# Second attention, first unit: row maxima among the last latent chunk's steps, loads between piece stores, combines ahead of the pieces

**Profiler page.** One profiled execution on the slowest core, in us unless ns is written; L12 is line 12 of the kernel. 1 busy time (PEld: TensorE's weight loads), 2 busy tenths in 40 slices (PEclk: granted clock), 3 DMA queues, 4 the chain that ended last, 5 costly groups with the idle time before them and its releaser, 6 DMA issues. The chain is left out here.

```text
span 1056.0 us, 15928 instructions
## 1 busy us (share of the span) xinstructions
PE 853.3 (81%) x5260; PEld 500.2 (47%) x5260; DVE 652.2 (62%) x1645; ACT 506.1 (48%) x789; POOL 370.3 (35%) x437
## 2 busy tenths in 40 slices
PE   4757989999989776897389999999987579998800
PEld 2424433333546655554134444444453468988700
DVE  2486456777437477758498888888634644345523
ACT  1232235666654287524205666666655146665500
POOL 7682500000003364565402222222213765055165
PEclk9889858999978889997769999999998789999955
DMA  4113852342404134223904876666202989799653
GB/s 140 24 61 65 170 94 40 48 70 41 131 1 155 53 116 131 66 85 91 178 30 61 161 160 147 143 142 126 66 2 72 391 258 315 240 294 279 205 156 104
DMA packets 133104, 134.90 MB, mean 128 GB/s; under 512 B 13936, under 2 KB 116512, under 8 KB 131872
## 3 DMA queue, kind: packets, MB, share of 16 engines
q1 hardware_dynamic: 123920, 107.66, 40.3%
q0 software_dynamic: 9104, 26.23, 8.5%
HBM read 73.92 MB, written 65.82 MB: 132 GB/s over the span
## 5 line engine op out<-in xcount | busy, mean ns | idle before, releaser
L1313 ACT ACTIVATE arena<-ps 128x1024 f32<-128x1024 f32 (+5 forms) x288 | 241.0, 881 | 188.2 <-PE ps L1597 186.8
L1636 PE MATMUL ps<-ks,arena 96*128 96x307 bf16 (+4 forms) x640 | 189.2, 344 | 26.5 <-DVEq L1231 20.0
L1597 PE MATMUL ps<-arena,ks 97*128 97x512 bf16 (+5 forms) x576 | 156.2, 356 | 3.2 <-DMA arena<-mT 2.5
L909 DVE TENSOR_REDUCE mA<-ps 128x1 f32<-128x512 f32 (+3 forms) x216 | 134.9, 664 | 21.4 <-PE ps L1641 12.4
L1614 PE MATMUL ps<-arena 128*32 128x512 f32 (+5 forms) x1152 | 138.9, 555 | 1.9 <-ACT arena L1313 0.6
L1636 PEld LDWEIGHTS ps<-ks,arena 96*128 96x128 bf16 x640 | 58.2, 100 | 158.0 <-issue 67.9
L909 DVE TENSOR_REDUCE mbf<-ps 128x1 bf16<-128x307 f32 x256 | 104.1, 470 | 28.7 <-PE ps L1636 28.0
L1243 DVE COPY tail<-wbig 128x512 f32 x128 | 56.5, 441 | 80.3 <-issue 50.8
L850 POOL DMA_INDIRECT oN<-sorted_y,wk_sb x64 | 61.5, 961 | 95.3 <-DMA sorted_y<-tail 65.6
L736 POOL TENSOR_TENSOR post<-eps 128x1 f32<-128x1 f32 x64 | 12.3, 193 | 214.7 <-ACT arena L1313 214.7
L1597 PEld LDWEIGHTS ps<-arena,ks 97*128 97x128 bf16 (+2 forms) x576 | 59.4, 113 | 35.8 <-ACT arena L1313 8.9
(11 more groups left out here) (225 smaller groups left out, 1427.2 us busy)
## 6 DMA issues: line engine op xcount, KB each, us to landing
ks<-sorted_x SPq DMA_DIRECT2D x64, 256.0 KB, 4.0
sorted_y<-tail SPq DMA_DIRECT2D x64, 256.0 KB, 3.2
sorted_x<-wk_sb SPq DMA_DIRECT2D x10, 1280.0 KB, 8.7
arena<-q_parts SPq DMA_DIRECT2D x96, 128.0 KB, 5.1
wbig<-in_e_w SPq DMA_DIRECT2D x8, 1024.0 KB, 16.3
q_parts<-arena SPq DMA_DIRECT2D x16, 384.0 KB, 2.5
ks<-k_parts SPq DMA_DIRECT2D x48, 128.0 KB, 7.7
sorted_x<-wk_sb SPq DMA_DIRECT2D x2, 1792.0 KB, 11.7
```

What stands on the lines that cost most here:

```text
L909: nc.vector.tensor_reduce(o, ps[:, bank, 0:per * w].rearrange("p (j k) -> p j k", j=per), AX.X, ALU.max).then_inc(free[bank], 1)
L1313: nc.scalar.activation(pT[0:n, g % 2, 2 * pair:2 * pair + 2, 0:w], ps[0:n, 2 * pair:2 * pair + 2, 0:w], ACT.Exp).then_inc(p_in[layer], 1)
L1597: mm = pe.matmul(ps[0:n, 2 * pair + j, 0:w], ks[0:QROWS + 1, a, hd, c * chunk:c * chunk + n], qs[0:QROWS + 1, a, hd, qh * QW + q0:qh * QW ...
L1636: mm = pe.matmul(ps[:, bank, j * w:(j + 1) * w], qs[0:QROWS, a, hd + j, qt * P:(qt + 1) * P], ks[0:QROWS, a, hd + j, k0:k0 + w], start=(j ...
```

**Old kernel.**

- median of 3 runs: 1055.83 us (1051.48 to 1066.31)
- the profiled execution, its own time: 1057.8 us
- its span in the trace: 1056.0 us
- mean granted TensorE clock: 0.885 of full speed
- busy: PE, DVE, ACT, POOL: 853.3, 652.2, 506.1, 370.3 us

**Task.**

```python
h = h + ffn0(layernorm(h))          # 8 experts, top 2, plus a shared expert
x = layernorm(h)
q = x @ wq_lat @ wq_heads           # latent width 64
k = x @ wk_lat @ wk_heads
v = x @ wv_lat @ wv_heads
att = softmax(where(causal, q @ k.T / 4, -inf))   # per head
h = h + (att @ v) @ w_proj + b_proj
h = h + ffn1(layernorm(h))          # 32 experts, top 4
```

**Patch.**

`("max", 0, i)` leaves the second attention's list and becomes `("fmax", i)` in `middle()`, four after each of the last chunk's steps from the first piece on and the rest behind the last. The combines and statistics of batch 1 are listed ahead of the first chunk's pieces. On SyncE's queue the third chunk's first two stores precede the loads of units 0 and 1, which are issued in groups of 3, 3, 2, 2, 1 and 1 (two loads each) between the other six stores.

```diff
--- before.py
+++ after.py
@@ -112,7 +112,7 @@
 
 
 RINGED = ("max", "maxrow", "turn", "xot", "xpr", "xtr", "xgate", "xrank", "xeid",
-          "sup", "sdn", "pt", "pu", "pd", "ytr", "lat", "pc", "vv")
+          "sup", "sdn", "pt", "pu", "pd", "ytr", "lat", "pc", "vv", "fmax")
 RING, WIDE = (4, 5, 7), (4, 5, 7, 0, 1, 2, 3, 6)
 
 
@@ -175,11 +175,19 @@
             out += r1[5:] + [("xrow", 1)]
         elif 0 <= qq - NQ0 - 3 < 8:
             out.append(("comb", 0, qq - NQ0 - 3))
-    out += norm_steps(0) + shared[2][:up] + shared[3][:up] + lat[0][:2] + shared[2][up:] + lat[0][2:4] + shared[3][up:]
-    for t in range(8):
-        out += lat[0][t + 4:t + 5] + [("comb", 1, t)]
-    out += lat[0][12:] + lat[1][:4] + norm_steps(1) + lat[1][4:]
-    return out + lat[2] + lat[3]
+    out += norm_steps(0) + shared[2][:up] + shared[3][:up] + lat[0][:2] + shared[2][up:]
+    stats, last = [norm_steps(1)[2 * c:2 * c + 2] for c in range(2)], norm_steps(1)[4:]
+    for c in range(2):
+        for half in range(2):
+            out += [("comb", 1, 4 * c + 2 * half + i) for i in range(2)] + stats[c][half:half + 1]
+        if c == 0:
+            out += lat[0][2:4] + shared[3][up:]
+    out += lat[0][4:] + last + lat[1] + lat[2]
+    firsts = [("fmax", i) for i in range(Plan(1).nm)]
+    out += lat[3][:4]
+    for n, s in enumerate(lat[3][4:]):
+        out += [s] + firsts[4 * n:4 * n + 4]
+    return out + firsts[4 * len(lat[3][4:]):]
 
 
 def weave(seq, at, gap, steps):
@@ -214,11 +222,11 @@
         _, bank, use = self.where[step]
         return bank, use + 1
 
-    def last_maxes(self, v):
+    def last_maxes(self, v, kind, nm):
 
         last = {}
-        for i in range(self.plan.nm):
-            bank, n = self.bank_uses(("max", v, i))
+        for i in range(nm):
+            bank, n = self.bank_uses(("max", v, i) if kind == "max" else (kind, i))
             last[bank] = n
         return last.items()
 
@@ -449,6 +457,7 @@
         NFIRST, NCONST = 2, 7
         PLANS = [Plan(0), Plan(1)]
         seq1 = PLANS[1].sequence()
+        seq1 = [s for s in seq1 if s[:2] != ("max", 0)]
         seq1 = weave(seq1, seq1.index(("scores", NU - 1, 0, 0)), 1, project_steps(0) + route_steps(0))
         seq0 = PLANS[0].sequence()
         seq0 = weave(seq0, seq0.index(("scores", NU - 1, 0, 0)), 1, project_steps(0))
@@ -509,20 +518,23 @@
                                      rows_[u, :, :, 0:w])\
                           .then_inc(qk_in[layer][a], 16)
 
+            def load_group(u, r):
+
+                for src, dst, sel_ in ((qd, qs, QPART), (kd, ks, KPART)):
+                    rows_ = src[sel_[r]].rearrange("b (g j r) t -> (b g) r j t", g=G4, j=G4)
+                    sp.dma_start(dst[16 * r:16 * r + 16, u, :, :], rows_[u]).then_inc(qk_in[1][u], 16)
+
             def pieces_stored(n):
 
                 for a in range(NPS):
                     sp.wait_ge(pc_out[a], 16 * ((n - a + NPS - 1) // NPS))
 
-            def first_loads(layer, n):
+            def first_loads(n):
 
                 pieces_stored(n)
-                if layer == 0:
-                    sp.wait_ge(dve_left, 1)
-                else:
-                    sp.wait_ge(mx_mm[0], STEPS[0].where[("sdn", NQ - 1, 1)][0] + 1)
-                load(layer, 0, 0)
-                load(layer, 1, 1)
+                sp.wait_ge(dve_left, 1)
+                load(0, 0, 0)
+                load(0, 1, 1)
 
             def clear_rows(i):
 
@@ -557,7 +569,7 @@
                 return (qd, b, i // 2, (i % 2) * QW, QW) if i < 4 else (kd, b, i - 4, 0, TOPK)
 
             store_pieces(0, NPC0 // B, q0, 0)
-            first_loads(0, NPC0 // B)
+            first_loads(NPC0 // B)
             store_pieces(NPC0 // B, NPC0 // B, q0, 0)
             pieces_stored(NPC0)
             attention_dma(0)
@@ -612,8 +624,13 @@
                 return (qd if i < 2 else kd, c // 2, i % 2, (c % 2) * QW, QW)
 
             store_pieces(NPC0, 8, q1, NPC0)
-            first_loads(1, NPC0 + 8)
-            store_pieces(NPC0 + 8, 8, q1, NPC0)
+            store_pieces(NPC0 + 8, 2, q1, NPC0)
+            pieces_stored(NPC0 + 8)
+            sp.wait_ge(mx_mm[0], STEPS[0].where[("sdn", NQ - 1, 1)][0] + 1)
+            for i, (r0, r1) in enumerate(((0, 3), (3, 6), (6, 8), (8, 10), (10, 11), (11, 12))):
+                for r in range(r0, r1):
+                    load_group(*divmod(r, 6))
+                store_pieces(NPC0 + 10 + i, 1, q1, NPC0)
             pieces_stored(NPC0 + 16)
             attention_dma(1)
 
@@ -897,12 +914,13 @@
 
             def attention_dve(layer):
                 steps = STEPS[layer]
-                nm, free = steps.plan.nm, mx_free[layer]
-
-                def max_step(v, i, k, bank):
-                    qt, k0, w, hd, per = steps.plan.maxes[i]
+                free = mx_free[layer]
+
+                def max_step(v, i, k, bank, of=layer):
+                    nm = PLANS[of].nm
+                    qt, k0, w, hd, per = PLANS[of].maxes[i]
                     dve.wait_ge(mx_mm[layer], k + 1)
-                    if layer == 0:
+                    if of == 0:
                         o = mbf[:, v % 2, hd:hd + per, qt]
                     else:
                         o = mA[:, v % 2, hd:hd + per, qt] if k0 == 0 else mB[:, v % 2, hd:hd + per, qt - 4]
@@ -911,14 +929,14 @@
                     if i < nm - 1:
                         return
 
-                    for b, n in steps.last_maxes(v):
+                    for b, n in steps.last_maxes(v, "max" if of == layer else "fmax", nm):
                         dve.wait_ge(free[b], n)
-                    if layer == 0:
-                        dve.sem_inc(m_in[layer], 1)
+                    if of == 0:
+                        dve.sem_inc(m_in[of], 1)
                     else:
                         nc.vector.tensor_copy(mbf[:, v % 2, :, 0:4], mA[:, v % 2, :, 0:4])
                         nc.vector.tensor_tensor(mbf[:, v % 2, :, 4:8], mA[:, v % 2, :, 4:8], mB[:, v % 2, :, :], ALU.max)\
-                          .then_inc(m_in[layer], 1)
+                          .then_inc(m_in[of], 1)
 
                 def max_row(v, k, bank):
                     dve.wait_ge(mx_mm[layer], k + 1)
@@ -1118,6 +1136,8 @@
                 for what, *i, at in steps.all:
                     if what == "max":
                         max_step(*i, *at[:2])
+                    elif what == "fmax":
+                        max_step(0, *i, *at[:2], 1)
                     elif what == "maxrow":
                         max_row(*i, *at[:2])
                     elif what == "turn":
@@ -1624,14 +1644,14 @@
                         mm = pe.transpose(ps[:, bank, t * P:(t + 1) * P], oc[:, qh, t * P:(t + 1) * P], ident[:])
                     mm.then_inc(mx_mm[layer], 1)
 
-                def max_scores(v, i, at):
-
-                    qt, k0, w, hd, per = plan.maxes[i]
+                def max_scores(v, i, at, of=layer):
+
+                    qt, k0, w, hd, per = PLANS[of].maxes[i]
                     a = v % 3
                     if i == 0:
-                        pe.wait_ge(qk_in[layer][a], 192 * (v // 3) + 192)
+                        pe.wait_ge(qk_in[of][a], 192 * (v // 3) + 192)
                     bank = ring_bank(at)
-                    diagonal = layer == 1 and k0 + w == (qt + 1) * P
+                    diagonal = of == 1 and k0 + w == (qt + 1) * P
                     for j in range(per):
                         mm = pe.matmul(ps[:, bank, j * w:(j + 1) * w], qs[0:QROWS, a, hd + j, qt * P:(qt + 1) * P],
                                        ks[0:QROWS, a, hd + j, k0:k0 + w], start=(j == 0),
@@ -1822,6 +1842,8 @@
                         values(*i)
                     elif what == "max":
                         max_scores(*i, at)
+                    elif what == "fmax":
+                        max_scores(0, *i, at, 1)
                     elif what == "maxrow":
                         max_row(*i, at)
                     elif what == "turn":
```

**Estimate beforehand.** VectorE was taken to bound the passage from the last latent chunk to the second attention, while standing idle there. Loads ending near 511 plus 29.3 us end near 540 instead of 553.2, 13 us less: 1043 us, range 1035 to 1053.

**Effect.** New time over old: 0.990, so faster.

| | before | changed |
|---|---|---|
| median | 1056.79 us (1051.48 to 1066.31, 7 runs) | 1047.37 us (1042.34 to 1053.60, 7 runs) |
| ratio of the changed kernel to the kernel before | | 0.990, 95% interval 0.986 to 0.994 |
| the profiled execution, its own time, and its span | 1057.8, 1056.0 us | 1053.6, 1051.9 us |
| mean granted TensorE clock | 0.885 | 0.901 |

The kernel became 9.4 us faster, about 1%. The page of the changed kernel, its 40 slices (26.3 us each), shows little of this: the rows keep their form, and the stage around the change still lies in the 18th to 21st slice.

The account below looks back on a forecast made before the run.

Parts of the forecast that it names:

- The wait for the queue: Before the last latent chunk: two third-chunk stores sent ahead of the 24 unit loads remove VectorE's 14.61 us wait.
- The early combines: Batch 1's combines and statistics ahead of the pieces: third chunk's rows skip four pieces' wait, 6 us taken of 7.6.
- The landing of unit 0's loads: Ahead of piece 13: loads begin again near 496; 12 of them, with a store between, end near 511.
- From there to the end of the maxima: Behind unit 0's loads: three pieces at 1.9 us, value copies at 1.64 and maxima at 21.9, together 29.3 us.
- The start of the attention behind it stays as it is: Behind the maxima: the second attention's start and all later stages stay unchanged, on the path to the end.
- The maxima fill the gaps between the last pieces: Last chunk on VectorE: unit 0's 38 row maxima, 21.9 us run alone before, fill gaps between the last pieces.
- The rival, loads that land at 525 or later: Interleaved loads and stores delay one another, the last chunk's pieces wait among the maxima: 1058 us; no separate chance given.

**Why the prediction was right, and which terms were off.**

**The main cause.** The kernel became 9.4 us faster (ratio 0.990, interval 0.986 to 0.994) because the third chunk's first stores no longer stand behind all 24 loads, which shortens the wait for piece buffers, and because the chunks arrive earlier. With the order of loads and stores alone, the stage from the last shared-expert addition to the first exponential went from 98.1 to 93.1 us, though the time of that kernel (ratio 0.9959, interval 0.9907 to 1.0011) just leaves no change possible; with the early combines as well, the stage went to 87.6 us, and that kernel took 0.9875 of the time before. The merged maxima did not help: with them the stage is 91.0 us.

**The wait for the queue: right in its cause, half in its size.** The prediction saw that ScalarE's 13.92 us and VectorE's 14.61 us came from a store issued behind the loads, and expected two stores ahead of them to end it. In the changed kernel neither wait is there, but TensorE now waits 16.30 us for unit 0's loads ahead of the last pieces. Where nothing hides it, with the order of loads and stores alone, ScalarE still waited 4.78 and 6.08 us for later stores, and VectorE's longest wait was 6.01 us. On the rings of a DMA engine, the Trainium skill says (DMA: Bandwidth & Descriptors, Queues, rings and completion order), descriptors are consumed in ring order. The trace agrees: before, the store went out at 507.08, and released ScalarE only at 519.60; from 495.87 to 517.4 the DMA engines moved about 150 GB/s, which makes up the loads' 3.1 MB, and then up to 385 GB/s.

**The early combines: right in direction, not free.** The prediction took 6 us. The third chunk's first piece came 28.5 us behind the last shared-expert addition instead of 36.0, 7.5 us earlier. But that piece now ran beside the bias additions of GpSimd, and its subtraction and cast took 2.33 and 2.47 us; another chunk's first piece takes 0.69 and 0.43, and this one, before, 2.12 and 0.43 with a wait ahead of it. With the additions moved behind the last piece these fell back and the stage lost 3.7 us, which shows the additions as the cause. They held GpSimd's own part of the piece as well, until 495.09, so the 3.7 us are not VectorE's slowing alone. The Trainium skill (SBUF — State Buffer, Who interferes with whom) says that a VectorE instruction with two SBUF inputs, or one in a two-port mode, contends with a GpSimd instruction that reads SBUF, and that the later of the two is blocked. The trace agrees: the two additions began at 489.95 and ended at 495.09, and the subtraction and the cast, which began at 490.54, ended at 495.37.

**The landing of unit 0's loads: the term that was mis-sized most.** The prediction put the start of the loads near 496 and their end near 511, which is 50.8 us behind the last shared-expert addition. They started at 499.45, and the scores that wait for them began at 515.86, 53.8 us behind it: 3.0 us late. Of these 1.6 us are the start, which the slowed piece's store held up, and 1.4 us the loads, which took 16.4 us instead of 15. From there to the end of the maxima 29.3 us were forecast and 30.4 measured.

**"The start of the attention behind it stays as it is": wrong.** From the end of the maxima to the first exponential it took 5.1 us before and 6.8 us in the changed kernel. The change of stage, where TensorE waits until VectorE has left, had stood ahead of the maxima, beside other waits; the merge put it behind them. These 1.7 us, the 3.0 and the 1.1 are the 5.8 us by which the stage missed its forecast of 85.2 (50.8, 29.3 and 5.1).

**"The maxima fill the gaps between the last pieces": wrong, and the useful miss.** The forecast counted TensorE's wait for the loads and the three pieces behind it, and its sum held no credit for the merge; but its words took the merge for a gain, and it was a loss. A gap was left, but too early to be filled: with the maxima listed behind the last piece, VectorE waited 6.32 us for that piece, and some 4 us of this wait were over when unit 0's loads landed. Merged among the steps, the maxima opened a gap of 9.31 us on VectorE instead, with three pieces behind it in TensorE's order. Left at the head of the attention, or listed behind the last piece, the same maxima gave a stage of 87.6 and 87.7 us and times of 1041.1 and 1041.0 us. The changed kernel was timed beside other runs of the kernel before than these two, and the intervals of the ratios overlap (0.986 to 0.994 against 0.983 to 0.992); that the merge costs 3.4 us rests on the timelines. With the combines in their old order they show the same sign: 93.1 us without the merge and 95.7 with it.

**The size.** 1043 us were forecast and 1047.4 measured, inside 1035 to 1053; of the 13 us forecast 9.4 came, and the stage gave 7.1 of the 12.9 forecast for it. The rival, loads that land at 525 or later, did not come: they landed at 515.9.

**What to carry to other kernels.**

When an engine waits for a buffer, look at what stands ahead of the buffer's store in its queue, and send the store first: here two stores ahead of 24 loads, and the loads in groups between the others, took 5.0 us from the stage, and work moved earlier was worth 2.9 us without that and 5.5 us with it. Work merged into an in-order list must have its inputs there when its turn comes, or all that stands behind it waits too; put it behind the last step that does not need them. And when a stage is pulled earlier, see beside which instructions of other engines it now runs.

**What the runs showed of the hardware.**

- Two GpSimd additions of 128x1024 f32 turned VectorE's 0.69 us subtraction into 2.33 us and its 0.43 us cast into 2.47 us. Beside the same additions four max-reduces out of PSUM took 2.48 us, as they do without them (514.69 to 523.93 in the kernel that adds the bias behind the last piece).
- The normalization of batch 1 (eight instructions of 128x256) took 5.25 us in the changed kernel, beside a GpSimd memset of 1x4096 that began at 476.09 and lasted 3.51 us, and 2.67 us in the kernel before, where that memset ran elsewhere. Only the first of the eight was long: it began at 476.76 and took 2.99 us, so that it ended 0.15 us behind the memset; the others took 0.40 us each. No run moved the memset, so the cause is not shown.
